# A two-layer relational graph convolution: register waits moved from TensorE to VectorE, place registers fetched inside a quad

### What is the reference?

```python
def _rgcn_layer(x, src, dst, edge_type, w_rel, root, bias):
    N = x.shape[0]
    seg = dst * NUM_REL + edge_type
    xs = x[src]
    sums = jax.ops.segment_sum(xs, seg, num_segments=N * NUM_REL)
    cnt = jax.ops.segment_sum(jnp.ones(seg.shape, x.dtype), seg, num_segments=N * NUM_REL)
    mean = (sums / jnp.maximum(cnt, 1.0)[:, None]).reshape(N, NUM_REL, -1)
    return jnp.einsum('nrd,rdo->no', mean, w_rel) + x @ root + bias

edge_type = jnp.argmax(msg[:, 16:-16], axis=1)          # edge_attr_42
h0 = jnp.maximum(_layernorm(x, axis=-1), 0.0)
h = jax.nn.relu(_rgcn_layer(h0, src, dst, edge_type, w_rel1, root1, b1))
out = x + _rgcn_layer(h, src, dst, edge_type, w_rel2, root2, b2)
```

### What was edited?

VectorE loads the two values of a unit and waits for `ready` and `clear` before it makes the first one-hot matrices of the unit; TensorE, which waits for the one-hot matrices anyway, no longer does. TensorE's load of the eight places of the next quad is put between the second and the third product of the present quad.

```diff
             def one_hots(layer, q):
+                if q % 3 == 0:
+                    u = q // 3 if layer == 0 else UNITS - 1 - q // 3
+                    need, clear = ((need_up, clear_up), (need_down, clear_down))[layer]
+                    groups = dve.value_load(need[0:1, u:u + 1], min_val=1, max_val=AG)
+                    fours = dve.value_load(clear[0:1, u:u + 1], min_val=1, max_val=BANKS)
+                    dve.wait_ge(S["ready"][layer], groups)
+                    alone(dve, S["dve_ticks"])
+                    dve.wait_ge(S["clear"][layer], fours)
+                    alone(dve, S["dve_ticks"])
                 wait(dve, S["added"][layer], q - 2)
...
-            def adds(layer, q):
+            def places_of(layer, q):
                 sq = q if layer == 0 else QUADS - 1 - q
-                if q % 3 == 0:
-                    u = q // 3 if layer == 0 else UNITS - 1 - q // 3
-                    need, clear = ((need_up, clear_up), (need_down, clear_down))[layer]
-                    groups = pe.value_load(need[0:1, u:u + 1], min_val=1, max_val=AG)
-                    fours = pe.value_load(clear[0:1, u:u + 1], min_val=1, max_val=BANKS)
-                    pe.wait_ge(S["ready"][layer], groups)
-                    alone(pe, S["pe_ticks"])
-                    pe.wait_ge(S["clear"][layer], fours)
-                    alone(pe, S["pe_ticks"])
                 _, at = nc.values_load_multi_w_load_instructions(
                     step_at[0:1, 4 * sq:4 * sq + 4, :].rearrange("p s v -> p (s v)"), engines=[mybir.EngineType.PE],
                     min_val=0, max_val=(4 * RING - 1) * C, skip_runtime_bounds_check_because="places modulo 32")
-                pe.wait_ge(S["hot"][layer], q + 1)
-                for k, b, step in quad_steps(layer, q):
-                    v = 2 * (step % 4)
-                    ins = T.matmul(sums[:, bass.ds(at[v + 1], C)], one_hot[:, b, :], eg_flat[:, bass.ds(at[v], C)],
-                                   start=False, stop=False, skip_group_check=True)
-                ins.then_inc(S["added"][layer], 1)
+                return at
+
+            def adds(layer):
+                after = places_of(layer, 0)
+                for q in range(QUADS):
+                    at = after
+                    pe.wait_ge(S["hot"][layer], q + 1)
+                    for n, (k, b, step) in enumerate(quad_steps(layer, q)):
+                        v = 2 * (step % 4)
+                        ins = T.matmul(sums[:, bass.ds(at[v + 1], C)], one_hot[:, b, :], eg_flat[:, bass.ds(at[v], C)],
+                                       start=False, stop=False, skip_group_check=True)
+                        if n == 1 and q + 1 < QUADS:
+                            after = places_of(layer, q + 1)
+                    ins.then_inc(S["added"][layer], 1)
```

More of the change, by code:

```diff
@@ L265, in build @@
                      "ends_T count_mm tables rels_made last_in "
-                     "mean centred shifted negated std par run_in bits dve_own pool_own act_own pe_ticks pool_ticks act_ticks").split():
+                     "mean centred shifted negated std par run_in bits dve_own pool_own act_own dve_ticks pool_ticks act_ticks").split():
             S[name] = sem(name)
@@ L1304, in adds @@
                     min_val=0, max_val=(4 * RING - 1) * C, skip_runtime_bounds_check_because="places modulo 32")
-                pe.wait_ge(S["hot"][layer], q + 1)
-                for k, b, step in quad_steps(layer, q):
-                    v = 2 * (step % 4)
-                    ins = T.matmul(sums[:, bass.ds(at[v + 1], C)], one_hot[:, b, :], eg_flat[:, bass.ds(at[v], C)],
-                                   start=False, stop=False, skip_group_check=True)
-                ins.then_inc(S["added"][layer], 1)
+                return at
[11 more added lines that the diff above has]
+                    ins.then_inc(S["added"][layer], 1)
             pe.wait_ge(S["tables"], 1)
             added_to("hT", "evac", len(ITEMS1))
-            for q in range(QUADS):
-                adds(0, q)
+            adds(0)
             pe.wait_ge(S["summed"][0], BANKS)
@@ L1348, in _ @@
             added_to("hT2", "evac2", len(ITEMS2))
-            for q in range(QUADS):
-                adds(1, q)
+            adds(1)
 _NAMES = {"x": "x", "src": "src", "dst": "dst", "attr": "edge_attr_42",
```

### What did one profiled run look like?

One profiled execution on the slowest core, in us unless ns is written; L12 is line 12 of the kernel. 1 busy time (PEld: TensorE's weight loads), 2 busy tenths in 40 slices (PEclk: granted clock), 3 DMA queues, 4 the chain that ended last, 5 costly groups with the idle time before them and its releaser, 6 DMA issues.

```text
span 1824.9 us, 25553 instructions
## 1 busy us (share of the span) xinstructions
PE 1188.8 (65%) x6406; PEld 1036.1 (57%) x6406; DVE 895.4 (49%) x3216; ACT 710.1 (39%) x1773; POOL 824.4 (45%) x810
## 2 busy tenths in 40 slices
PE   0696677778866555665665888877656555655555
PEld 0465567777755444554554788777555554554554
DVE  7998998777533333333332555544333333333332
ACT  0696679999822222222221333322222222222221
POOL 0307877771543333333411777775264433333310
PEclk9997889999956666556556999988855555555555
DMA  7004657754333433222212666899354433222222
GB/s 189 1 3 121 188 178 238 216 181 135 101 113 117 144 116 118 73 87 80 78 68 87 187 190 203 279 296 293 122 147 120 143 115 95 74 85 72 77 63 58
DMA packets 211308, 239.58 MB, mean 131 GB/s; under 512 B 19119, under 2 KB 173161, under 8 KB 210921
## 3 DMA queue, kind: packets, MB, share of 16 engines
q1 hardware_dynamic: 185832, 185.99, 32.2%
q0 software_dynamic: 25344, 51.96, 10.3%
HBM read 139.20 MB, written 98.68 MB: 130 GB/s over the span
## 4 chain that ended last, share of the span: by engine, by line
PE 35%; issue 16%; POOL 8%; DVE 5%; DMA 4%; ACT 4%; SPq 0%; ACTq 0%; DVEq 0%; POOLq 0%
PE sums L1308 32%; POOL eg L567 8%; DVE one_hot L990 5%; DMA xr<-pre 4%; PE sums L1187 2%; ACT sums L1111 2%; ACT acc L1121 2%; PE sums L1173 1%; PE sums L1287 0%; DVE outr L1020 0%; DMA eg<-pre,src_pre 0%; SPq L370 0%; DMA pre<-acc 0%; SPq L484 0%; DMA eg<-slots,place 0%
## 5 line engine op out<-in xcount | busy, mean ns | idle before, releaser
L1308 PE MATMUL sums<-eg,one_hot 128*128 x2344 | 584.0, 428 | 419.9 <-issue 273.5
L1308 PEld LDWEIGHTS sums<-eg,one_hot 128*128 128x128 f32 x2344 | 503.2, 317 | 501.8 <-issue 501.8
L990 DVE TENSOR_SCALAR one_hot<-n_no,near,inv 128x128 f32<-128x128 f32 x1172 | 329.3, 351 | 681.4 <-PE sums L1308 681.4
L567 POOL DMA_INDIRECT eg<-slots,place x392 | 373.3, 952 | 616.7 <-PE sums L1308 418.2
L1187 PE MATMUL sums<-w_all,dT 128*128 128x128 f32 (+1 forms) x2400 | 368.9, 308 | 89.9 <-ACT outr L1069 39.5
L1121 ACT ACTIVATE acc<-sums 128x512 f32<-128x512 f32 x196 | 117.0, 597 | 751.6 <-PE sums L1308 751.6
L1187 PEld LDWEIGHTS sums<-w_all,dT 128*128 128x128 f32 x2400 | 333.4, 207 | 122.0 <-issue 108.5
L567 POOL DMA_INDIRECT eg<-in_x,src_all x200 | 224.0, 1120 | 134.4 <-DVE src_all L743 71.3
L567 POOL DMA_INDIRECT eg<-pre,src_pre x200 | 207.8, 1039 | 128.0 <-DMA pre<-acc 67.3
L1141 ACT ACTIVATE dT<-sums,b1c 128x512 f32<-128x512 f32 x150 | 95.8, 684 | 205.6 <-PE sums L1173 205.4
L1111 ACT ACTIVATE sums<-acc 128x512 f32<-128x512 f32 x196 | 116.7, 600 | 41.7 <-PE sums L1287 14.5
(11 more groups left out here) (198 smaller groups left out, 750.6 us busy)
## 6 DMA issues: line engine op xcount, KB each, us to landing
xr<-in_x SPq DMA_DIRECT2D x96, 512.0 KB, 5.1
slots<-outr SPq DMA_DIRECT2D x52, 512.0 KB, 3.3
pre<-acc SPq DMA_DIRECT2D x49, 512.0 KB, 2.8
out_rows<-acc SPq DMA_DIRECT2D x48, 512.0 KB, 3.3
pre<-outr SPq DMA_DIRECT2D x19, 512.0 KB, 3.5
acc<-pre SPq DMA_DIRECT2D x19, 512.0 KB, 4.0
xr<-pre SPq DMA_DIRECT2D x19, 512.0 KB, 8.1
spill<-outr SPq DMA_DIRECT2D x19, 512.0 KB, 3.9
```

The costliest lines, as they stand in the source:

```text
L567: pool.indirect_dma_start(eg[:, e % 4, k, :], None, table, bass.IndirectOffsetOnAxis(ap=rows[:, K * e + k:K * e + k + 1], axis=0)).then_in ...
L990: ins = V.tensor_scalar(one_hot[:, b, :], n_no[:, :], near[:, step:step + 1], inv[:, step:step + 1], ALU.is_equal, ALU.mult)
L1308: ins = T.matmul(sums[:, bass.ds(at[v + 1], C)], one_hot[:, b, :], eg_flat[:, bass.ds(at[v], C)], start=False, stop=False, skip_group_chec ...
```

### What were the times without the change?

| what | value |
|---|---|
| time, median of 3 | 1821.54 us (1819.78 to 1828.23) |
| profiled execution: time, span | 1826.61 us, 1824.9 us |
| granted TensorE clock, mean over the span | 0.718 |
| busy over the span: PE, DVE, ACT, POOL | 65%, 49%, 39%, 45% |
| one-hot matrices (L990, DVE), both walks | 329.3 us busy, 351 ns each |
| gathers of tiles in the walks (L567, POOL) | 373.3 us busy, 392 of 952 ns |
| sums out of PSUM (L1121, ACT), banks loaded (L1111, ACT) | 117.0 us, 116.7 us busy |
| first to last start of a matmul of the first walk and of the second | about 504 to 1000 us, about 1310 to 1820 us |

### Did it help?

Run time went down by 8.8%.

The changed kernel takes 1663.26 us (median of 3, 1661.63 to 1665.68) against 1821.54 us, a ratio of 0.9124 with a 95% interval of 0.9084 to 0.9164: 158 us less. The profiled execution has a span of 1659.6 us and a mean granted clock of 0.754.

A forecast was written before the change was run, and what follows sets the result against it. The walks were taken to bound the time; with VectorE or TensorE's left gaps holding a unit at 7 to 8 us of about 10, 98 units times 2.6 us saved 255 us, giving 1565 us, between 1480 and 1670.

The forecast's parts named there:

- a gain of 255 us: Over 98 units of the two walks: 2 to 3 us of about 10 saved, taken as 98 times 2.6 us.
- TensorE's loads and waits, not late data, make its idle time: In the walks: nearly all of TensorE's 419.9 us idle read as register loads and waits; VectorE's one-hots finished well before.
- Taking the two loads and waits away saves 3.4 us a unit: On TensorE: 4.0 less 0.6 us in the first walk, about 3.3 in the second; up to 330 us over 98 units.
- Fetching places amid a quad is worth at most 130 us: On TensorE: at best 294 gaps of 0.45 us, only as far as the load overlaps the two products ahead.
- otherwise the 0.45 us gap just moves into the quad: On TensorE: without overlap of the load with the products ahead, the gap between quads reappears amid the quad.
- VectorE, with the two loads at 3.4 us and three quads of one-hots, holds a unit at 6.7 to 7 us: In the walks: VectorE's 3.4 us plus three quads of 1.11 us make 6.7 us, about 7 with semaphores.
- A range up to 1670 us: Whole kernel: forecast 1565 us, between 1480 and 1670, with chance 0.93 of being faster by over 0.5%.
- left gaps: TensorE's gaps remaining beside three quads of 2.07 us, 6.2; they or VectorE hold a unit at 7 to 8 us.

### Why was the prediction right in direction and too large in its gain?

The kernel became faster because TensorE no longer makes, once in each unit of three quads, two loads of single registers and two waits; these had added about 1.64 us to TensorE's row of register loads, which set the pace of the walks. A quad takes 2.5 us whatever its products take: 1.92 us for the load of its eight places, as the trace records it, and 0.6 us for addresses, with the products beside the load. 98 units times 1.64 us is 161 us; 158 us was measured, all of it in the two scatter walks (488.2 and 505.3 us before, 408.1 and 426.6 us after). With the waits moved and the fetch of places left where it was, the kernel took 1675.1 us; with the fetch moved alone, 1820.5 us against 1824.2 us. So the move of the waits is the gain; the fetch amid a quad is worth nothing measurable by itself, and some 12 us beside the move.

The prediction said 1565 us, within 1480 to 1670, and a gain of 255 us: 2.6 us for each unit of about 10 us. With 1.64 us in place of 2.6 the same sum gives 1661 us. Point by point:

- *TensorE's loads and waits, not late data, make its idle time, although the profile names VectorE in the second walk.* Right. The signals after TensorE's waits stand at 1485.5 to 1485.7 us, while its products still ran, and it then stood idle until 1487.91 us: what was left to come was the load of the next quad's places, recorded at 1.93 us.
- *Taking the two loads and waits away saves 3.4 us a unit.* This is the term that was mis-sized, and the main error: it measured 1.64 us. I took the whole gap ahead of a unit, less an ordinary gap, for the price of the two loads. But the gap in the first walk held a second thing, and in the second walk I added a gap that had none of the two loads in it: once a unit, a load of places is slowed by the 512 KB store of a finished group. In the second walk of the kernel before, that was the stretch of 3.84 us against 2.55, with 173 GB/s of transfers beside it and a load of 3.25 us in place of 1.92. That part the change can't remove, and it is still there after: 3.30 us against 2.5, with 204 GB/s beside it. With the second walk's stores cut to 64 KB a group, its length fell from 426.6 to 376.5 us, about 1.0 us a unit, no load in it took over 2.06 us, and the first walk, left alone, stayed at 408.7 us.
- *Fetching places amid a quad is worth at most 130 us, otherwise the 0.45 us gap just moves into the quad.* The second came true: the gap is now amid the quad, 0.45 us long. The load already ran beside most of the products when it stood between quads (from 1477.82, beside products from 1477.36 to 1479.43 us). Its period is 2.5 us with 2.07 us of products and with 1.15 us of them, so it isn't the products plus a gap but the load that counts, and another place in the program doesn't shorten it: an ordinary one takes 1.92 us in either.
- *VectorE, with the two loads at 3.4 us and three quads of one-hots, holds a unit at 6.7 to 7 us.* Wrong. From VectorE's first load to its last signal pass 1.39 us (median), not 3.4, and VectorE kept a pace of 4.78 us a unit, with the same loads and waits, where TensorE loaded four words for a quad in place of eight places. In the changed kernel TensorE's three loads of places with their addresses hold the unit: 7.56 us, and 0.7 to 1.1 us more for the slowed one, make 8.3 to 8.6 of the 8.3 to 8.7 us that a unit takes.
- *A range up to 1670 us.* The time lies 7 us inside its upper end, which is owed to the width of the range; the "left gaps" held the unit, which I named but priced at 7 to 8 us.

That the loads of places set the pace was tested by making them shorter: with the two places of a step packed into one word, four registers for a quad, a load took 0.33 us, a quad 1.44 us and the kernel 1315.0 us. Two causes act there together and weren't told apart: the shorter load, and products that take 1.25 us in place of 2.07 because the granted clock rose from 0.59 to 0.99 in the first walk. The higher clock alone would not have done it: with eight registers a quad took 2.5 us at the higher clock too.

The Trainium skill, "Runtime: NRT & Kernel Launch", section "Instruction fetch mechanics", gives some 200 ns for each register of a load, even of several, from HBM. These loads read SBUF, and their times don't go by the number of registers alone: one of 32 bits takes 0.31 us, four of 32 bits 0.33 us, eight of 16 bits 1.92 us. The last alone is near the page's figure, at 0.24 us each.

What stays open: whether the number of the registers or their width makes the load of eight places long; by which way a store slows a load; and why the slowed loads take longer with the waits moved alone, where all loads of places sum to 667.2 us against 651.2 us with the fetch moved too; and what holds the kernel with four words beyond the 1.44 us of an ordinary quad.

### What carries over to other kernels?

Where an engine takes addresses from registers, divide a start-to-start period, not a gap, among its causes: a period that stayed at 2.5 us while the products took 1.15 or 2.07 us was a chain of register loads, and it shrank with a shorter load (two places in a word), not with a moved one. The trace records such loads under their own line, though they aren't counted as busy: read their time there before a gap is priced. Before a gap that recurs once a unit is put down to the instructions that stand there, see which transfers run beside it. A wait that moves to an engine with time to spare is worth what it added to the chain, which the signals after it show.

### What did the runs show of the hardware that was not expected?

- A load of registers from SBUF on TensorE took 0.31 us for one of 32 bits, 0.33 us for four of 32 bits and 1.92 us for eight of 16 bits (medians).
- Such a load is slowed by a 512 KB store out of SBUF beside it: the slowed loads of eight took 2.66 us on average in the first walk and 2.99 us in the second, against 1.92 us. With stores of 64 KB no load of the second walk took over 2.06 us and the walk lost 50 us; 512 KB reloads into SBUF, which still ran there, didn't slow them. The Trainium skill, "SBUF — State Buffer", section "SBUF: two separate sides", says that engine ports and the DMA's ports can't contend; here the loads are slowed, and no run shows by which way they read SBUF.
- Where the gaps were gone the granted clock was higher: 0.59 in the first walk with products 2.07 us of each 2.5 us, most of them at the 1.2 GHz level; 0.99, at the 2.4 GHz level, with gaps of 0.16 us between products of 1.25 us. So with the shorter load the products beside it were faster too, 1.25 us in place of 2.07.
